# The end of a typed graph layer as one stage over node blocks, with the products of all three types side by side in two banks

**Profiler page.** How to read it: one execution, slowest core, us unless ns; L and a number is a source line. 1 busy time by engine, 2 the same in 40 slices (tenths; PEclk the granted TensorE clock), 3 DMA queues, 4 the chain that set the end, 5 groups by cost and what they waited for, 6 DMA issues and landing times. The chain is left out here.

```text
span 10221.3 us, 116388 instructions
## 1 busy us (share of the span) xinstructions
PE 6248.8 (61%) x25078; PEld 4724.2 (46%) x25079; DVE 5154.4 (50%) x8812; ACT 2241.4 (22%) x5049; POOL 4139.8 (41%) x4373
## 2 busy tenths in 40 slices
PE   4966676665434544788888888445555544555554
PEld 2545555554233333455555555344444433444443
DVE  3147777774323323555555555534444454444445
ACT  1211222211300000233333333322222222222221
POOL 0034554440076666333333333054444424444442
PEclk9977777777666666899999999766666666666666
DMA  2246666653032233333333333133333323333332
GB/s 91 97 148 180 189 192 175 188 170 84 12 98 86 86 92 86 99 102 102 102 104 107 102 102 103 41 111 100 99 96 100 101 54 100 101 98 103 102 102 72
DMA packets 439678, 1093.31 MB, mean 107 GB/s; under 512 B 102452, under 2 KB 177296, under 8 KB 439410
## 3 DMA queue, kind: packets, MB, share of 16 engines
q0 software_dynamic: 249344, 763.23, 26.9%
q1 hardware_dynamic: 190180, 328.60, 9.7%
HBM read 1009.55 MB, written 81.94 MB: 107 GB/s over the span
## 5 line engine op out<-in xcount | busy, mean ns | idle before, releaser
L781 POOL DMA_INDIRECT st_rows<-g_table,st_stage_idx x1632 | 1560.0, 956 | 1691.5 <-DVE st_msg L2339 1217.0
L2504 PE MATMUL st_psM<-st_msg,st_hot 128*128 128x273 f32 x3264 | 966.8, 458 | 423.1 <-DVE st_msg L2339 347.6
L882 POOL DMA_INDIRECT st_rows<-kv_table,st_stage_idx x832 | 827.5, 995 | 893.1 <-PE st_psM L1226 614.5
L2490 PE MATMUL st_psE<-st_side_alpha,st_hotrow 128*128 128x16 f32 x3264 | 694.9, 360 | 622.1 <-issue 605.1
L1831 PE MATMUL st_psC<-st_w,st_rT 128*128 128x256 f32 x3264 | 900.0, 423 | 225.5 <-ACT st_rT L1792 193.7
L2490 PEld LDWEIGHTS st_psE<-st_side_alpha,st_hotrow 128*128 128x128 f32 x3264 | 718.9, 328 | 674.4 <-issue 656.9
L2504 PEld LDWEIGHTS st_psM<-st_msg,st_hot 128*128 128x128 f32 x3264 | 714.7, 225 | 632.8 <-issue 238.2
L781 POOL DMA_INDIRECT st_rows<-h_table,st_stage_idx x816 | 832.5, 1020 | 429.1 <-issue 238.3
L712 POOL DMA_INDIRECT st_rows<-p_table,st_stage_idx x816 | 847.6, 1039 | 303.0 <-issue 221.2
L1831 PEld LDWEIGHTS st_psC<-st_w,st_rT 128*128 128x128 f32 x3264 | 634.3, 204 | 624.1 <-ACT st_rT L1792 403.0
L1727 DVE TENSOR_TENSOR st_pre<-st_psP,st_rows 128x512 f32<-128x512 f32 x816 | 526.9, 685 | 646.8 <-PE st_psP L1825 439.3
(11 more groups left out here) (407 smaller groups left out, 10111.2 us busy)
## 6 DMA issues: line engine op xcount, KB each, us to landing
st_dst_row<-in_dst_row SPq DMA_DIRECT2D x310, 512.0 KB
kv_table<-st_rows_out SPq DMA_DIRECT2D x25, 1560.0 KB, 5.6
st_ea<-in_ea SPq DMA_DIRECT2D x103, 256.0 KB
st_rows<-g_table,st_stage_idx POOLq DMA_INDIRECT x1632
st_pens<-pen_table SPq DMA_DIRECT2D x208, 72.0 KB
st_rows<-kv_table,st_stage_idx POOLq DMA_INDIRECT x832
st_rows<-h_table,st_stage_idx POOLq DMA_INDIRECT x816
st_rows<-p_table,st_stage_idx POOLq DMA_INDIRECT x816
```

The costliest lines, as they stand in the source:

```text
L781: pool.indirect_dma_start(out=rows[:, slot, j, :], out_offset=None, in_=table, in_offset=bass.IndirectOffsetOnAxis(ap=stage_idx[:, g, u * ...
L882: pool.indirect_dma_start(out=rows[:, slot, j, :], out_offset=None, in_=kv_table, in_offset=bass.IndirectOffsetOnAxis(ap=stage_idx[:, g, u ...
L2490: last = nc.tensor.matmul(expanded[:, j, u, :], onehots[:, j, :], alphas.rearrange("p n h -> p (n h)"), start=(fresh and j == 0), stop=Tru ...
L2504: last = nc.tensor.matmul(out[:, 0:MSG_W], onehots[:, j, :], msg[:, n, j, :], start=(j == 0), stop=(j == SLOTS - 1))
```

**Timings so far.**

| | us |
|---|---|
| Time, median of 3 (lowest to highest) | 10156.97 (10148.26 to 10159.42) |
| The profiled execution, its own time | 10223.11 |
| Its span in the profile | 10221.3 |

**Reference program.**

```python
def typed_linear(inp_, W, b):                       # three node types
    y = jnp.einsum('ni,tio->tno', inp_, W) + b[:, None, :]
    return y[node_type, ar]
...
t_rel = hsum.reshape(n, r, out_dim)                 # sums over incoming edges, by relation
present = cnt.reshape(n, r) > 0
nrel = jnp.maximum(present.sum(-1), 1).astype(x.dtype)
t = (t_rel * present[..., None].astype(x.dtype)).sum(1) / nrel[:, None]
trans = typed_linear(t, Wa, ba)
alpha = jax.nn.sigmoid(skip)[node_type][:, None]
out = trans * alpha + x * (1.0 - alpha)
mu = out.mean(-1, keepdims=True)
var = out.var(-1, keepdims=True)
normed = (out - mu) * jax.lax.rsqrt(var + LN_EPS) * ln_g[node_type] + ln_b[node_type]
has_msg = present.any(-1)[:, None]
return jnp.where(has_msg, normed, x)
...
h = jnp.maximum(_layernorm(x, axis=-1), 0.0)
x = x + _L0_gnn_ref(h, ...)
h = jnp.maximum(_layernorm(x, axis=-1), 0.0)        # the input of the next layer
```

**Modification.**

`typed_combine`, `finish_typed`, one call of `norm_stats` and `store_normed` become one stage. The work on node blocks is written out in turns: in turn k each engine does a step of block k, k-1, ... k-8. Each block is transposed once, unmasked; its products with all three weight matrices go side by side into two banks, with the bias product beside them, and VectorE adds the four parts, each type's by a per-node share (type mask x sigmoid of skip / number of relations). GpSimd gets three operations of each block. Both LayerNorms and the store to DRAM are part of the turns. The DMAs are issued in another order and from two queues, the wait for all six late loads becomes separate waits, and the sum over six relations becomes additions. The coefficient code and the one-hot loop of `typed_combine` are moved as they are. Removed lines that the code above shows are left out.

```diff
-    def typed_combine():
...
     def finish_typed():
 
...
+LAST = 8
...
     S = st.sem
...
+    tT = st.sb("tT", [P, 2, 2, P])
...
+    h = st.sb("h", [P, 4, D])
+    h2 = st.sb("h2", [P, 3, D])
+    kept = st.sb("kept", [P, D])
...
+    psT = [st.ps(f"psT{n}", [P, 512]) for n in range(2)]
+    psY = [st.ps(f"psY{n}", [P, 1024]) for n in range(2)]
+    psG = [st.ps(f"psG{n}", [P, 512]) for n in range(2)]
+    ps_flag, ps_coef, psM = psY[0], psT[0], psG
+    def turns():
+        for k in range(NB + LAST + 1):
+            yield k, lambda lag, k=k: [k - lag] if 0 <= k - lag < NB else []
     with nc.Block() as block:
         @block.sync
         def _(sp):
...
+            sp.dma_start(values[:, :, :, :].rearrange("s n r d -> s (n r d)"),
+                         open_table.rearrange("s n d -> s (n d)")).then_inc(S["values"], 16)
+            ends_in(sp, 0)
+            sp.dma_start(NODE[:, :, 0:SUM_W], acc_table[0:NPAD, :].rearrange("(b p) d -> p b d", p=P)).then_inc(S["node_in"], 16)
+            sp.dma_start(X[:, :, :], a["x"].rearrange("(b p) d -> p b d", p=P)).then_inc(S["x_in"], 16)
+            sp.dma_start(src_idx[:, 0:NT], a["src"]).then_inc(S["late"], 16)
...
+            for b in range(NB):
+                sp.wait_ge(S["h2"], START + b + 1)
+                sp.dma_start(h_table[b * P:(b + 1) * P, :], h2[:, b % 3, :]).then_inc(S[f"h_out{b % 3}"], 16)
+            sp.wait_ge(S["late"], 16 * 4)
+            for n in range(3):
+                sp.wait_ge(S[f"h_out{n}"], 16 * len(range(n, NB, 3)))
+        @block.gpsimd
+        def _(pool):
...
+            pool.wait_ge(S["prep"], START + 1)
+            for k, block_at in turns():
+                for b in block_at(3):
+                    pool.wait_ge(S["h"], START + b + 1)
+                    nc.gpsimd.tensor_tensor(kept[:, :], h[:, b % 4, :], no_msg[:, b:b + 1].to_broadcast([P, D]),
+                                            ALU.mult).then_inc(S["kept"], 1)
+                    pool.wait_ge(S["kept"], START + b + 1)
+                    nc.gpsimd.tensor_tensor(rows_of(X, b), rows_of(X, b), kept[:, :], ALU.add).then_inc(S["xh"], 1)
+                    pool.wait_ge(S["xh"], START + b + 1)
+                for b in block_at(5):
+                    pool.wait_ge(S["part"], START + b + 1)
+                    pool.wait_ge(S["affine_used"], START + b + 1)
+                    nc.gpsimd.tensor_tensor(rows_of(X, b), rows_of(X, b), rows_of(NODE, b), ALU.add).then_inc(S["x_added"], 1)
 
         @block.scalar
         def _(act):
...
+            ends_in(act, 1)
+            act.dma_start(skip[:, :], a["skip"].partition_broadcast(P)).then_inc(S["w_in"], 16)
...
+            act.wait_ge(S["coefs"], START + 1)
+            nc.scalar.activation(run[:, :], run[:, :], ACT.Exp).then_inc(S["acted"], 1)
+            act.wait_ge(S["w_in"], 16 * 9)
+            nc.scalar.activation(skip_col[:, :], skip_col[:, :], ACT.Sigmoid).then_inc(S["sk"], 1)
             nc.scalar.activation(skip[:, :], skip[:, :], ACT.Sigmoid).then_inc(S["sk"], 1)
+            act.wait_ge(S["sk"], START + 2)
+            nc.scalar.activation(ba[:, :], ba[:, :], ACT.Copy, scale=skip_col[:, 0:1]).then_inc(S["bias"], 1)
             act.wait_ge(S["prep"], START + 1)
...
+            act.wait_ge(S["x_in"], 16)
+            for k, block_at in turns():
+                for b in block_at(1):
+                    act.wait_ge(S["tT_ps"], START + b + 1)
+                    if b >= 2:
+                        act.wait_ge(S["trans"], START + b - 1)
+                    nc.scalar.copy(tT[:, b % 2, :, :].rearrange("p a c -> p (a c)"), psT[b % 2][:, 0:2 * P]).then_inc(S["tT"], 1)
+                    if b >= 4:
+                        act.wait_ge(S["mixed"], START + b - 3)
+                        act.wait_ge(S["xh"], START + b - 3)
+                    nc.scalar.activation(h[:, b % 4, :], rows_of(X, b), ACT.Relu, bias=nmr[:, b:b + 1],
+                                         scale=rstd[:, b:b + 1]).then_inc(S["h"], 1)
+                for b in block_at(3):
+                    act.wait_ge(S["var1"], START + b + 1)
+                    nc.scalar.activation(std1[:, b:b + 1], std1[:, b:b + 1], ACT.Sqrt).then_inc(S["std1"], 1)
+                for b in block_at(4):
+                    act.wait_ge(S["norm_ready"], START + b + 1)
+                    nc.scalar.activation(rows_of(NODE, b), rows_of(NODE, b), ACT.Identity, bias=shift[:, b:b + 1],
+                                         scale=rs[:, b:b + 1]).then_inc(S["normed"], 1)
+                for b in block_at(7):
+                    act.wait_ge(S["var2"], START + b + 1)
+                    nc.scalar.activation(std2[:, b:b + 1], std2[:, b:b + 1], ACT.Sqrt).then_inc(S["std2"], 1)
+                for b in block_at(8):
+                    act.wait_ge(S["nmr2"], START + b + 1)
+                    if b >= 3:
+                        act.wait_ge(S[f"h_out{b % 3}"], 16 * (b // 3))
+                    nc.scalar.activation(h2[:, b % 3, :], rows_of(X, b), ACT.Relu, bias=nmr[:, b:b + 1],
+                                         scale=rstd[:, b:b + 1]).then_inc(S["h2"], 1)
 
         @block.vector
         def _(dve):
             v = nc.vector
             link = Link(dve, S["link_dve"])
...
+            dve.wait_ge(S["values"], 16)
+            dve.wait_ge(S["coef_cols"], START + 1)
+            for side in range(SIDES):
+                part = scaled[:, side % 2, :, :]
+                link(v.tensor_tensor(
+                    part.rearrange("s r (h d) -> s r h d", h=H0),
+                    values[:, side, :, 0:D].rearrange("s r (h d) -> s r h d", h=H0),
+                    ps_coef[0:NS, side * G:(side + 1) * G].rearrange("s (h r) -> s r h", h=H0).unsqueeze(3).to_broadcast(
+                        [NS, RELS, H0, D // H0]), ALU.mult))
+                v.tensor_reduce(comb[:, side, D:SUM_W], values[:, side, :, D:SUM_W].rearrange("s r d -> s d r"), AX.X, ALU.add)
+                half = RELS // 2
+                link(v.tensor_tensor(part[:, 0:half, :], part[:, 0:half, :], part[:, half:RELS, :], ALU.add))
+                link(v.tensor_tensor(part[:, 0, :], part[:, 0, :], part[:, 1, :], ALU.add))
+                last = v.tensor_tensor(comb[:, side, 0:D], part[:, 0, :], part[:, 2, :], ALU.add)
+                if side < SIDES - 1:
+                    link(last)
+            last.then_inc(S["comb"], 1)
+            dve.wait_ge(S["sk"], START + 2)
+            for t in range(TYPES):
+                last = v.tensor_scalar(share[:, t, :], type_mask[:, t, :], skip[:, t:t + 1], None, ALU.mult)
+            link(last)
+            link(v.tensor_tensor(alpha[:, :], share[:, 0, :], share[:, 1, :], ALU.add))
+            link(v.tensor_tensor(alpha[:, :], alpha[:, :], share[:, 2, :], ALU.add))
+            link(v.tensor_scalar(beta[:, :], alpha[:, :], -1.0, 1.0, ALU.mult, ALU.add))
+            dve.wait_ge(S["node_in"], 16)
...
             link(v.tensor_scalar(present[:, :, :], NODE[:, :, D:D + RELS], 0.0, None, ALU.is_gt))
             link(v.tensor_reduce(nrel[:, :], present[:, :, :], AX.X, ALU.add))
             link(v.tensor_scalar(has_msg[:, :], nrel[:, :], 0.0, None, ALU.is_gt))
+            v.tensor_scalar(no_msg[:, :], has_msg[:, :], -1.0, 1.0, ALU.mult, ALU.add)
             link(v.tensor_scalar(nrel[:, :], nrel[:, :], 1.0, None, ALU.max))
             link(v.reciprocal(nrel[:, :], nrel[:, :]))
...
+            v.tensor_tensor(share[:, :, :], share[:, :, :], nrel[:, :].unsqueeze(1).to_broadcast([P, TYPES, NB]),
+                            ALU.mult).then_inc(S["prep"], 1)
+            for k, block_at in turns():
+                for b in block_at(2):
+                    dve.wait_ge(S["h"], START + b + 1)
+                    dve.wait_ge(S["trans"], START + b + 1)
+                    v.scalar_tensor_tensor(rows_of(NODE, b), h[:, b % 4, :], beta[:, b:b + 1], psY[b % 2][:, TYPES * D:],
+                                           ALU.mult, ALU.add).then_inc(S["mix0"], 1)
+                for b in block_at(5):
+                    dve.wait_ge(S["normed"], START + b + 1)
+                    dve.wait_ge(S["affine"], START + b + 1)
+                    v.scalar_tensor_tensor(rows_of(NODE, b), rows_of(NODE, b), has_msg[:, b:b + 1], psG[b % 2][:, 0:D],
+                                           ALU.mult, ALU.mult).then_inc(S["part"], 1)
+                for b in block_at(2):
+                    dve.wait_ge(S["mix0"], START + b + 1)
+                    v.scalar_tensor_tensor(rows_of(NODE, b), psY[b % 2][:, 0:D], share[:, 0, b:b + 1], rows_of(NODE, b),
+                                           ALU.mult, ALU.add).then_inc(S["mix1"], 1)
+                for b in block_at(5):
+                    dve.wait_ge(S["xh"], START + b + 1)
+                    v.scalar_tensor_tensor(rows_of(X, b), psG[b % 2][:, D:2 * D], has_msg[:, b:b + 1], rows_of(X, b),
+                                           ALU.mult, ALU.add).then_inc(S["affine_used"], 1)
```

(144 more changed lines are left out.)

176 lines of the change are left out of this document (69 added, 107 removed).

**After the run.** The changed kernel takes 9965.2 us (median, 9960.21 to 9987.88) beside 10155.85 us before (median of four runs, one more than in the table of the time before). The forecast was 9969 us.

| part | before, us | after, us | forecast to save | saved |
|---|---|---|---|---|
| stage start to first one-hot | 79.7 | 62.9 | 33 | 16.8 |
| one-hot loop | 49.2 | 47.7 | 0 | 1.5 |
| to the first mixing | 16.0 | 5.9 | 12 | 10.1 |
| to the next layer's first copy (L793) | 303.0 | 121.6 | 143 | 181.4 |
| stretch | 447.9 | 238.1 | 188 | 209.8 |

The account below looks back on a forecast made before the run. The prediction took the layer's last four stages as one serial stretch of about 444 us, its engines mostly waiting for each other. Savings of 33 + 12 + 143 = 188 us gave 10157 - 188 = 9969 us, range 9935 to 10020.

Parts of the forecast that it names:

- VectorE waits 28.9 us for a load that only the next layer needs; that goes: Start of the stretch: separate waits remove 28.9 us, additions for four long reductions some 4 us more, 33 us in all.
- 12 of 16 us between the one-hot loop and the first mixing go: Stage change, weight loads and sigmoid after the one-hot loop: about 4 of 16 us stay, saving 12 us.
- VectorE sets about 5.6 us a block: Block pipeline: VectorE the slowest engine, 140 us plus 16 to fill and drain, 156 instead of 299, saving 143 us.
- TensorE at 4.9 us: Pipeline, per block: six products 2.9 us, bias and two transposes about 1.0, and the affine product at half of 2.1.
- 5.1 with gaps to 5.5: VectorE per block: six fused operations at 0.48 us, two statistics at 0.4, eight small at about 0.17; gaps added.
- The idea that the affine product (each node's scale and shift, by its type) halves at full clock: TensorE in the pipeline: 2.1 us at clock 0.50, estimated at half of it at clock 0.99.
- What is saved here is saved in the time: Whole stretch at the layer's end: every later pass starts only after it, so its 188 us come off the time.

Follow-up runs that it names:

- run 59: Not a run number: the words are "a run 59 us faster"; the kernel before, unchanged, traced in its fastest run, 9872.4 us, 59 us under its median.
- run 66: Not a run number: the words are "a run 66 us slower"; the kernel before, unchanged, in the first measurement's trace, 66 us above its median.

**Why the prediction came true in its time, and not in all its steps.**

The main cause of the result is that blocks overlap. In the old kernel TensorE, ScalarE and VectorE took turns on one block (VectorE waited 70.6 us for products); in the new one TensorE is busy for 87.00 of 87 us in the filled pipeline. With the same work but one block at a time, a block took 14.7 us instead of 4.43, the rewritten stretch 490.6 us instead of 241.4, and the kernel was 1.2% slower than the old one. Some 2 of these 10 us a block are TensorE's granted clock, 0.65 in the mean instead of 1.00: the products with the weights took 133 us instead of 81 over all blocks. The new form of the products alone, in the old stages, made the stretch 38 us longer, not shorter: what it saves in transposes and masked copies goes back as additions on the one chain, and the clock of its loop was 0.84 instead of 0.99. It pays only where another block fills the gaps. Splitting the turns into two sweeps over the blocks cost 22 us of the stretch, so most of the gain needs overlap, not a single sweep.

- **"VectorE waits 28.9 us for a load that only the next layer needs; that goes", with the additions 33 us: mis-sized.** It measured 16.8. The wait was real, but behind it stood the transfer of the partial sums themselves (2.5 MB): with a wait of their own in the old kernel, 16.0 of the 28.9 us stayed. The change moved that transfer ahead of the small loads that the first coefficient work needs, and VectorE's wait for these rose from 17.5 to 31.2 us. With the small loads first again, it was 6.7 us, but 18.6 us of waiting for the partial sums came behind it. A wait for several loads names the last one; what remains when it is taken out is the wait for the one before it.
- **"12 of 16 us between the one-hot loop and the first mixing go": near.** It measured 10.1.
- **"VectorE sets about 5.6 us a block": wrong engine and too long.** A turn takes 4.43 us and TensorE sets it: it waits for no other engine, while VectorE waits for it in every turn. The forecast had TensorE at 4.9 us; its products do sum to that, but overlap at their ends. VectorE's 16 operations take about 4.0 us of a turn (79.33 of the 87 us), not 5.1 with gaps to 5.5: operations that don't wait for each other start 0.40 us apart at 0.48 us each, and most of the gaps that I added don't exist. The pipeline with its tail to the next layer took 121.6 us, and the part saved 181.4 instead of 143. The idea that the affine product (each node's scale and shift, by its type) halves at full clock held: 2.1 to 1.02 us.
- **"What is saved here is saved in the time": not all of it.** The stretch gave 209.8 us and the time fell by 190.7. Measured again on a chip where the old kernel takes 9915.1 us, it gave 204.9, and the time fell by 138. This step was not questioned in the forecast. The start gave 16 us less than forecast and the rest of the kernel took 19 us back, while the pipeline gave 38 more; these cancel, so a forecast of 9969 us beside 9965 measured was in part luck.

Of what is lost outside the stretch, one part is shown in the traces. In the second attention pass, long after the change, ScalarE's exp at the head of 15 turns comes about 2.5 us late with nothing to wait for but its own instructions: 41.4 us idle against 6.4 in the old kernel (41.3 and 6.4 in the traces of the first measurement), while 91 packets of instructions are fetched in that pass instead of 14. Writing out the old kernel's loops over node blocks, with no other change, did the same: 41.9 us and 90 packets. With 105 idle copies early in the changed kernel's ScalarE program, which moved its later code and left the stretch as long (241.1 us), 41.4 fell to 5.7 us, the packets to 15, and the attention passes from 3455.8 to 3411.0 us. So the place of ScalarE's code causes the delay. What it costs in time is less sure: with the copies the changed kernel took 161 us less than the old one, without them 138 less in another set of runs, and the intervals overlap. The Trainium skill, page "Runtime: NRT & Kernel Launch", section "Instruction fetch mechanics", says that an engine holds two blocks of code, fetched in sequence, and that a taken branch to code outside them stalls for a fetch; the trace agrees, by the 2.5 us at 15 of 16 turns of the loop and by the packets.

What stays open: with those copies some 44 us were still lost outside. The edge-network pass took 2199 us in that trace against 2157 in the old kernel's, at a granted clock of 0.95 against 0.97; no run isolates it. The old kernel, run again as it is, was 0.2% off itself, its trace is of a run 59 us faster than its median, and the changed kernel's own trace beside it is 33 us longer even ahead of the stretch, where nothing was changed. In the traces of the first measurement the attention passes took 3459.6 and 3464.7 us before and after, though ScalarE's delay differs there too. The trace before is there of a run 66 us slower than its median; how much of the delay reaches the end is not shown.

**What to carry to other kernels.**

Before a form with fewer operations on one engine and more on another is counted as a gain, ask whether another block fills the gaps: here the form alone made its stretch 38 us longer, and with turns it was part of a gain of 1.8%. Size a removed wait by the next one behind it, not by its length. When loops are written out, compare the passes behind them as well: look at "issue" waits at the head of their turns and at the instruction packets, and try idle instructions to move the code.

**What the runs showed of the hardware.**

- Moving ScalarE's later code by 105 instructions made the attention passes, which begin some 3,900 us after them, 45 us shorter in the trace (3455.8 to 3411.0 us).
- Independent VectorE operations of 0.48 us on 128x256 started 0.40 us apart, dependent ones 0.51 us. One that ran beside a GpSimd addition of 0.72 us took 0.48 us as well.
- A load of 2.5 MB held up small loads issued behind it: the issue of one of 9.6 KB stood for 23.25 us on SyncE and for 22.81 us on ScalarE, and with the small loads first VectorE's wait for them fell from 31.2 to 6.7 us.
- The affine product took 2.07 us at a granted clock of 0.50 and 1.02 us at 1.00. In the kernel with two sweeps the clock was 0.98 in the first, with TensorE busy for 80.00 of 80 us, and 0.51 in the second, with 42.72 of 56 us.
